# Row 0 of a two-layer graph kernel in two strips, with half blocks of column 0 between them

## What was changed

Row 0 is worked in two strips of 256 nodes. All 16 half blocks of strip 0 come first; the strip is turned and normed by itself, which gives x1 for two of the four tiles of column 0. From then on half blocks (i, 0) of rows 2 to 15 ("A": tiles 0 and 1, both products) are worked between the half blocks of strip 1, and the other halves of those blocks ("B": tiles 2 and 3) follow in steps 1 and 2. The blocks (i, 0) of rows 2 to 15 and the blocks of row 0 are now loaded in two halves of 512 KB each; a strip's half block is read in runs of 256 numbers (1 KB), where a whole block has runs of 8 KB. Blocks taken ahead rise from 12 and 8 (columns 0 and 1) to 14, 13 and 6 (columns 0, 1 and 2). Homes in SBUF for the added rows take the place of one slot: 17 slots in place of 18, and at most 11 kept blocks in place of 12. The A and B events alternate between two PSUM banks, of which one is the second column bank, not yet in use. ScalarE stores the A sums, VectorE adds those of B and E.

```diff
-SLOTS = 18
-KEPT = 12
+SLOTS = 17
+KEPT = 11
-HEAD = {1: 1, 2: 4}
-EARLY_ROWS = {1: 12, 2: 8}
+HEAD = {1: 0, 2: 2, 3: 4}
+FILL = 4
+LATE = 2
+BACK = 3
+EARLY_ROWS = {1: 14, 2: 13, 3: 6}
-XU_AFTER = (2, 4, 6)
+XU_AFTER = (1, 3, 5)
+STRIP = BLK // 2
+HALF = TPB // 2
...
     if k == 0:
-        return [("U", j) for j in range(NB)]
+        strips = [[("S", j, part) for j in range(NB)] for part in range(2)]
+        fore = [("A", i, 0) for i in early_rows(1)]
+        return strips[0] + strips[1][:FILL] + mix(fore[:-LATE], strips[1][FILL:]) + fore[-LATE:]
...
+    aft = [("B", i, 0) for i in early_rows(1)]
+    if k == 1:
+        early = aft[:len(aft) - BACK]
...
     if early:
-        return free[:HEAD[k]] + mix(early, free[HEAD[k]:] + hot[:1] + cold + hot[1:] + spread(band, [("L", k - 1)]))
+        return mix(free[:HEAD[k]], aft[len(aft) - BACK:] if k == 2 else []) + mix(early, free[HEAD[k]:] + hot[:1] + cold + hot[1:] + spread(band, [("L", k - 1)]))
...
-        ahead_more = sb("ahead_more", [P, BLK])
+        ahead_more = sb("ahead_more", [P, 3, BLK])
-        AHEAD_OUT = psum[:, 7, :]
+        AHEAD_OUT = [psum[:, 7, :], COL[1]]
+        STRIPS = [psum[:, n, 0:STRIP] for n in range(2)]
-        ahead_homes = [closing_operands[:, n, :] for n in range(TPB)] + [ahead_more[:, :], agg2[:, PAIRS - 1, :]]
+        ahead_homes = [closing_operands[:, n, :] for n in range(TPB)] + [ahead_more[:, n, :] for n in range(3)]
...
-                sp.dma_start(adj_slots[:, slot], adj[i, j]).then_inc(slot_loaded[slot], 16)
+                tiles = {"fore": slice(0, HALF), "aft": slice(HALF, TPB)}.get(part, slice(0, TPB))
+                nodes = {"strip0": slice(0, STRIP), "strip1": slice(STRIP, BLK)}.get(part, slice(0, BLK))
+                sp.dma_start(adj_slots[:, slot, tiles, nodes],
+                             adj[i, j][:, tiles, nodes]).then_inc(slot_loaded[slot], 16)
...
-            flushed = [0]
-            begun = set()
+            kept_ahead = [0]
             def keep_ahead(i):
                 low = slice(low_half(i) * D, (low_half(i) + 1) * D)
                 up = slice((1 - low_half(i)) * D, (2 - low_half(i)) * D)
-                if i not in begun:
-                    begun.add(i)
-                    act.wait_ge(block_used, ahead_end[flushed[0]])
-                    nc.scalar.copy(up_ahead[i], AHEAD_OUT[up, :]).then_inc(ahead_out, 1)
-                    nc.scalar.copy(agg2[low, i // 2, :], AHEAD_OUT[low, :]).then_inc(ahead_out, 1)
-                flushed[0] += 1
+                bank = AHEAD_OUT[kept_ahead[0] % 2]
+                act.wait_ge(block_used, ahead_end[kept_ahead[0]])
+                nc.scalar.copy(up_ahead[i], bank[up, :]).then_inc(ahead_kept, 1)
+                nc.scalar.copy(agg2[low, i // 2, :], bank[low, :]).then_inc(ahead_kept, 1)
+                kept_ahead[0] += 1
...
-                for ev in events[k]:
-                    if ev[0] == "E":
+                if k == 0:
+                    act.wait_ge(block_used, strip_end)
+                    nc.scalar.copy(agg1[:, 0:STRIP], STRIPS[0]).then_inc(strip_out, 1)
+                    act.wait_ge(strip_var, 1)
+                    nc.scalar.activation(stat[:, 3, 0:HALF], stat[:, 2, 0:HALF], ACT.Sqrt).then_inc(strip_std, 1)
+                    for ev in events[0][:-LATE]:
+                        if ev[0] == "A":
+                            keep_ahead(ev[1])
+                    act.wait_ge(block_used, step_end[0])
+                    nc.scalar.copy(agg1[:, STRIP:BLK], STRIPS[1]).then_inc(up_out, 2)
+                    act.wait_ge(ln_var, 1)
+                    nc.scalar.activation(stat[:, 3, HALF:TPB], stat[:, 2, HALF:TPB], ACT.Sqrt).then_inc(ln_std, 1)
+                    for ev in events[0][-LATE:]:
                         keep_ahead(ev[1])
+                    continue
...
+                elif k in ROWS_AHEAD:
+                    nc.scalar.copy(agg1[low, :], UP[k % 2][low, :]).then_inc(up_out, 1)
...
+            def norm_strip(part):
+                here = slice(part * HALF, (part + 1) * HALF)
+                h = work[:, here, :]
+                agg = NAT[:, part * HALF * D:(part + 1) * HALF * D].rearrange("p (t d) -> p t d", d=D)
+                if part == 0:
+                    dve.wait_ge(xd_ready, 2 * CHUNKS)
+                    dve.wait_ge(strip_turned, 1)
+                else:
+                    dve.wait_ge(strip_x1, 1)
+                    dve.wait_ge(nat_done, 1)
...
+                then(nc.vector.tensor_tensor(lead[:, here], h[:, :, 0], stat[:, 5, here], ALU.mult))
+                nc.vector.tensor_tensor(feats[:, here, D + 1:2 * D], h[:, :, 1:D],
+                                        stat[:, 5, here].unsqueeze(2).to_broadcast([P, HALF, D - 1]),
+                                        ALU.mult).then_inc(x1, 1)
...
             def add_ahead(i):
                 up = slice((1 - low_half(i)) * D, (2 - low_half(i)) * D)
-                if i in begun:
-                    dve.wait_ge(block_used, ahead_end[flushed[0]])
-                    dve.wait_ge(ahead_out, 2 * flushed[0])
-                    nc.vector.tensor_tensor(up_ahead[i], AHEAD_OUT[up, :], up_ahead[i],
-                                            ALU.add).then_inc(ahead_out, 1)
-                    nc.vector.tensor_tensor(agg2[low, i // 2, :], AHEAD_OUT[low, :], agg2[low, i // 2, :],
-                                            ALU.add).then_inc(ahead_out, 1)
-                begun.add(i)
-                flushed[0] += 1
+                n = kept_ahead + added[0]
+                bank = AHEAD_OUT[n % 2 if n < 2 * kept_ahead else 0]
+                dve.wait_ge(block_used, ahead_end[n])
+                dve.wait_ge(ahead_kept, 2 * kept_ahead)
+                if added[0]:
+                    dve.wait_ge(ahead_added, 2 * added[0])
+                nc.vector.tensor_tensor(up_ahead[i], bank[up, :], up_ahead[i], ALU.add).then_inc(ahead_added, 1)
+                nc.vector.tensor_tensor(agg2[low, i // 2, :], bank[low, :], agg2[low, i // 2, :],
+                                        ALU.add).then_inc(ahead_added, 1)
...
+            def strip(v, part):
+                blk = arrived(v)
+                if v.j == 0:
+                    pe.wait_ge(ones_made, 1)
+                if v.j % (NB // CHUNKS) == 0:
+                    pe.wait_ge(xd_ready, 2 * (v.j // (NB // CHUNKS)) + 2)
+                for t in range(TPB):
+                    h = t % 2
+                    done = nc.tensor.matmul(STRIPS[part][h * D:(h + 1) * D, :], feats[:, v.j * TPB + t, 0:D],
+                                            blk[:, t, part * STRIP:(part + 1) * STRIP],
+                                            start=v.j == 0 and t < 2, stop=v.j == NB - 1 and t >= TPB - 2)
+                done.then_inc(block_used, 1)
+            def turn_strip(part):
+                if part == 0:
+                    pe.wait_ge(strip_out, 1)
+                    pe.wait_ge(consts_made, 1)
+                else:
+                    pe.wait_ge(up_out, 2)
+                for c in range(part * HALF, (part + 1) * HALF):
+                    for h in range(2):
+                        nodes = slice(c * P + h * D, c * P + (h + 1) * D)
+                        done = nc.tensor.matmul(NAT[h * D:(h + 1) * D, c * D:(c + 1) * D], agg1[:, nodes],
+                                                ident_two[:, :], start=True, stop=True)
+                done.then_inc(strip_turned if part == 0 else nat_done, 1)
+            kept_ahead = sum(ev[0] == "A" for ev in events[0])
+            begun_with = [None, None]
+            def bank_read(n):
+                if n is None:
+                    return
+                if n < kept_ahead:
+                    pe.wait_ge(ahead_kept, 2 * (n + 1))
+                else:
+                    pe.wait_ge(ahead_added, 2 * (n + 1 - kept_ahead))
+            def ahead_event(v, tiles, inside=None):
+                n = ahead[0]
+                b = n % 2 if n < 2 * kept_ahead else 0
+                blk = arrived(v)
+                bank_read(begun_with[b])
+                bank = AHEAD_OUT[b]
+                low = low_half(v.i)
+                for t in tiles:
+                    nc.tensor.matmul(bank[(1 - low) * D:(2 - low) * D, :], feats[:, v.j * TPB + t, 0:D],
+                                     blk[:, t, :], start=t == tiles[0], stop=t == tiles[-1])
+                    done = nc.tensor.matmul(bank[low * D:(low + 1) * D, :], feats[:, v.j * TPB + t, D:2 * D],
+                                            blk[:, t, :], start=t == tiles[0], stop=t == tiles[-1])
+                    if inside is not None and t == tiles[0]:
+                        turn_strip(inside)
+                done.then_inc(block_used, 1)
+                begun_with[b] = n
+                ahead[0] += 1
...
+            strips_done = events[0].index(("S", NB - 1, 1)) + 1
+            for e, ev in enumerate(events[0]):
+                v = next(use)
+                if ev[0] == "S":
```

(119 more changed lines are left out.)

## The program it belongs to

```python
keep = (u >= 0.1)
x_drop = x * keep / 0.9
x1 = layernorm(x + adj @ x_drop)                  # layer 1, x is 8192 x 64
deg = clip(sum(adj, axis=1) + 1.0, 1.0, None)
h_neigh = (adj @ x1 + x1) / deg                   # layer 2, the same adj
z = relu(concat([x1, h_neigh], axis=1) @ W + b)
out = layernorm(x1 + z / max(norm(z), 1e-12))
```

## Where the time went without the edit

| | before |
|---|---|
| median of 3 runs | 938.57 us (938.37 to 938.66) |
| profiled execution, its own time | 938.61 us |
| span of its trace | 936.8 us |
| TensorE busy | 898.4 us, 96% of the span |
| VectorE / ScalarE / GpSimd busy | 242.0 / 71.4 / 53.6 us |
| mean granted TensorE clock | 0.991 |
| moved by DMA | 353.08 MB, mean 377 GB/s; `adj` in 330 loads of 1024 KB |
| TensorE's waits for loads of `adj` (line 851) | 12.2 us in 14 waits |

### Profiler output for the unedited kernel

How to read it: one execution, slowest core, us unless ns; L and a number is a source line. 1 busy time by engine, 2 the same in 40 slices (tenths; PEclk the granted TensorE clock), 3 DMA queues, 4 the chain that set the end, 5 groups by cost and what they waited for, 6 DMA issues and landing times.

```text
span 936.8 us, 10384 instructions
## 1 busy us (share of the span) xinstructions
PE 898.4 (96%) x4400; PEld 423.6 (45%) x4400; DVE 242.0 (26%) x591; ACT 71.4 (8%) x173; POOL 53.6 (6%) x101
## 2 busy tenths in 40 slices
PE   4789999999999999999999999999999999999994
PEld 1123333343335555455544455444555445556661
DVE  2210012243033131313040121301300303006787
ACT  2111120000000000000000000000000001004332
POOL 1000000000000000000000000000000000001223
PEclk9899999999999999999999999999999999999997
DMA  9999999999999999999999999989989987889991
GB/s 362 421 422 420 422 420 421 420 422 421 417 420 411 392 364 391 370 420 389 358 402 361 423 375 377 367 317 424 359 327 418 396 303 262 312 307 400 421 397 46
DMA packets 50193, 353.08 MB, mean 377 GB/s; under 512 B 5858, under 2 KB 5858, under 8 KB 7906
## 3 DMA queue, kind: packets, MB, share of 16 engines
q1 hardware_dynamic: 48816, 350.51, 93.5%
q10 hardware_dynamic: 1330, 1.90, 0.6%
HBM read 350.29 MB, written 2.10 MB: 376 GB/s over the span
## 4 chain that ended last, share of the span: by engine, by line
PE 90%; DMA 5%; DVE 2%; SPq 1%; ACT 1%; issue 0%; DVEq 0%; ACTq 0%
PE psum L851 40%; PE psum L862 23%; PE psum L906 19%; PE psum L920 4%; PE psum L922 4%; DMA adj_slots<-in_adj 3%; DMA adj_slots<-in_u 2%; PE psum L959 1%; SPq L310 1%; SPq L299 0%; DVE stat L700 0%; DVE feats L727 0%; DVE stat L722 0%; PE psum L876 0%; DVE closing_operands L664 0%
## 5 line engine op out<-in xcount | busy, mean ns | idle before, releaser
L851 PE MATMUL psum<-adj_slots,feats 128*64 128x512 f32 x1888 | 611.4, 599 | 23.2 <-DMA adj_slots<-in_adj 12.2
L906 PE MATMUL psum<-adj_slots,feats 128*64 128x512 f32 x800 | 348.6, 592 | 0.0
L851 PEld LDWEIGHTS psum<-adj_slots,feats 128*64 128x64 f32 x1888 | 213.3, 138 | 262.2 <-issue 233.2
L862 PE MATMUL psum<-adj_slots,feats 128*64 128x512 f32 x1088 | 267.8, 592 | 0.0
L862 PEld LDWEIGHTS psum<-adj_slots,feats 128*64 128x64 f32 x1088 | 128.6, 137 | 98.6 <-issue 76.9
L906 PEld LDWEIGHTS psum<-adj_slots,feats 128*64 128x64 f32 x800 | 100.9, 136 | 87.6 <-issue 87.6
L599 DVE TENSOR_TENSOR agg<-psum,agg 128x512 f32<-128x512 f32 (+1 forms) x50 | 34.5, 691 | 377.9 <-PE psum L862 270.8
L920 PE MATMUL psum<-adj_slots,feats 128*64 128x512 f32 x160 | 72.1, 593 | 0.7 <-DVE feats L581 0.7
L922 PE MATMUL psum<-adj_slots,feats 128*64 128x512 f32 x160 | 72.2, 594 | 0.0
L334 POOL TENSOR_TENSOR adj_slots<-adj_slots,ident 128x128 f32<-128x128 f32 x64 | 27.1, 454 | 787.5 <-PE psum L851 787.5
L440 ACT COPY agg<-psum 64x512 f32<-64x512 f32 x13 | 7.5, 579 | 550.9 <-PE psum L851 446.8
(11 more groups left out here) (77 smaller groups left out, 225.0 us busy)
## 6 DMA issues: line engine op xcount, KB each, us to landing
adj_slots<-in_adj SPq DMA_DIRECT2D x330, 1024.0 KB, 10.8
adj_slots<-in_x SPq DMA_DIRECT2D x4, 512.0 KB, 14.5
adj_slots<-in_u SPq DMA_DIRECT2D x4, 512.0 KB, 15.3
out<-agg ACTq DMA_DIRECT2D x7, 256.0 KB, 6.0
out<-agg SPq DMA_DIRECT2D x1, 256.0 KB, 2.0
w_both<-in_w ACTq DMA_DIRECT2D x2, 16.0 KB, 7.3
w_lead<-in_w ACTq DMA_DIRECT2D x2, 16.0 KB, 8.7
w_both<-in_b ACTq DMA_DIRECT2D x1, 0.2 KB
```

What stands on the lines that cost most here:

```text
L851: yield nc.tensor.matmul(UP[k % 2][h * D:(h + 1) * D, :], feats[:, v.j * TPB + t, 0:D], blk[:, t, :], start=not seen[h], stop=not todo[h])
L862: yield nc.tensor.matmul(bank[h * D:(h + 1) * D, :], feats[:, v.j * TPB + t, D:2 * D], blk[:, t, :], start=not seen[h], stop=last and t == ...
L906: done = nc.tensor.matmul(LOW[k % 2], feats[:, v.j * TPB + t, D:2 * D], adj_slots[:, v.slot, t, :], start=not lows, stop=lows == lows_todo ...
```

## Expected

Loads were taken to bind early (until 237 us before the change), TensorE late. A gain of about 5 us, less 1 to 2.5 us in the closing columns and perhaps 0.5 us for banks, gave 935.2 us, from 930.5 to 940.5 us.

## On the chip

About level: a run takes 0.46% more time than it did.

| | before | after |
|---|---|---|
| median | 938.47 us (938.36 to 938.66, 4 runs) | 942.85 us (942.73 to 943.23, 4 runs) |
| ratio after / before | | 1.0046, 95% interval 1.0034 to 1.0058 |
| span of the trace | 936.8 us | 940.9 us |
| moved by DMA | 353.08 MB | 356.25 MB |

The change makes the kernel slower by 4.4 us, and the spans show 4.1 us of it.

A forecast was written before the change was run, and what follows sets the result against it.

The forecast's parts named there:

- loads set the time early and TensorE later: Whole kernel: loads hold the chain until 55 us and again until 237 us; late in the kernel TensorE is the limit.
- 12.6 MB (x, u and strip 0): Start of the changed kernel: strip 0 needs 12.6 MB and ends near 35 us.
- The 50.9 MB: Through step 1: some 50.9 MB arrive by about 125 us, for 101 us of matmuls.
- strongest way to the other side: 1 KB runs and 256-column matmuls cost over half of whole ones, closing columns wait for loads: near 942 us; slower 0.20.
- its three conditions: 1 KB runs dearer than half, 256-column matmuls dearer than half, closing columns waiting for loads with the lost slot.
- A lag of 23 us when the half blocks of column 0 begin: After strip 0: half blocks begin near 40 us with 17 us of work done, so TensorE lags 23 us.
- 24 to 26 us through step 1: Through step 1 of the changed kernel: TensorE lags 24 to 26 us behind its own work.
- The gain is about 5 us: Whole kernel: gain of about 5 us from smaller early lag and no second hold-up, before terms against it.
- the second hold-up: Before the change, loads bind again until 237 us, with 2 to 3 us lost.
- The second hold-up goes: Steps 2 and 3, with 19 blocks of both products, give slack back, so the hold-up until 237 us goes.
- One block fewer kept gives back 1 to 2.5 us in the closing columns: Closing columns, loads at full rate to 913 us: one added load of 2.5 us may give back 1 to 2.5 us.
- New waits between banks, 0.5 us: New waits between banks may cost another 0.5 us against the gain.

## Afterwards

### Why the prediction was wrong

**Forecast: 935.2 us, 3.4 us faster. Measured: 942.85 us, 4.4 us slower.** The main cause of the measured outcome is that the strips of row 0 are loaded in runs of 1 KB. With the blocks of row 0 laid out so that the same half blocks lie in runs of 4 KB, and nothing else altered, the kernel took 938.9 us, 3.9 us less than the changed kernel and as much as the one before. With the blocks of row 0 cut into such 1 KB halves in the otherwise unchanged kernel, it took 947.35 us, 8.7 us more; cut into halves with runs of 4 KB it took 940.1 us.

**That loads set the time early and TensorE later: right.** The changed kernel's lag grows until row 3 and is then constant at 39.9 us through row 15. All of the loss was made by then. (The lag is the time at which a row ends less the matmul work done until then.)

**The step that failed: loads in halves were priced at the rate of whole blocks.** The forecast priced 12.6 MB (x, u and strip 0) and the bytes of step 1 by 421 to 424 GB/s. In the stretch that holds strips alone the queue moved 348 GB/s with its engines busy throughout, so a half block of a strip cost 1.50 us in place of 1.25 us. For the 32 halves that is 8 us. The 50.9 MB that the forecast had arrive by about 125 us were there at 133.5 us.

The forecast had dear short runs in its strongest way to the other side, with 942 us. That this number is near 942.85 us is in good part luck, since of its three conditions only that one held. The closing columns lost no time. And matmuls of 256 columns need not cost more than half of whole ones: with row 0 in runs of 4 KB, where a strip's half block and the next one of column 0 ran back to back, its four matmuls were done in 0.87 us (59.67 to 60.54 us), and two of 512 columns take 0.86 us.

**"A lag of 23 us when the half blocks of column 0 begin": 30 us.** They began at 47.15 us with 20 half blocks of strips done, which is 20 x 0.858 = 17.2 us of work. Of the 7 us missed, 5 are the 1 KB runs of these half blocks (20 x 0.25 us). By 47.15 us 16.1 MB had been moved, which the unchanged kernel had moved by 41.5 us. The norm did not set this start: it ended at 46.17 us, and TensorE, busy with a strip until 46.8 us, then waited 0.35 us for the load of the first half block. From ScalarE's copy of the strip's sums to the end of the norm it was 5.3 us (40.85 to 46.17 us), where 4 to 5 us were forecast, against 5.4 us for the whole width in the unchanged kernel, so half the width saved next to nothing.

**"24 to 26 us through step 1": 37.8 us.** In step 1 one half block of column 0 now stands beside each block of row 1, where a whole one stood before. Such a pair has 16 records, 3.43 us of matmuls, and 1.57 MB, 3.75 us of loads at 419 GB/s. So loads hold TensorE up until 117.8 us, when 44.3 MB have been moved. The unchanged kernel had moved 44.5 MB at 109.0 us (queue until 117.8 us in the changed kernel, until 109.0 us in the unchanged one):

```profile
DMA packets 22821, 44.34 MB, mean 376 GB/s; under 512 B 1164, under 2 KB 17548, under 8 KB 21373
DMA packets 6675, 44.51 MB, mean 408 GB/s; under 512 B 733, under 2 KB 733, under 8 KB 1757
```

The later rows give none of the 8.8 us between them back, and they turn a gain into the loss: 942.85 less 8.8 is 934 us. That figure is an estimate; no run had the changed order with loads at the old rate. By the same estimate the lag would have been 37.8 less 8.8, or 29 us, still 3 to 5 us above the forecast. That is a second fault: the forecast weighed all bytes of step 1 against all of its work, but the loads bind in its middle. When the hold ends 80 of the 101 us of work are done, and TensorE does the remaining 21 us at full rate (99 records from 118 to 139 us).

**"The gain is about 5 us": not what its terms give.** The forecast put the lag before at some 31 us (32 us by its own row: 62.85 us less 72 matmuls of 0.4292 us) and 2 to 3 us more at the second hold-up, and the lag after at 24 to 26 us. That makes 7 to 10 us and not 5. So that 934 us lies near the forecast of 935.2 us does not bear out its sum.

**Why long runs alone gave the loss back but not the gain.** With row 0 in runs of 4 KB the last hold ended at 114.3 us with 44.9 MB moved, still 4.3 us later than the unchanged kernel had moved as much (110.0 us). By the bytes moved until each time, 1.0 us of this was lost in the first 10 us (239 GB/s in place of 282), 0.9 us between 30 and 40 us, where the rate dipped, and 1.8 us between 40 and 80 us. Packets of 4 KB moved at 410 GB/s in place of 421; half loads with such runs in row 0 of the unchanged kernel cost 1.45 us. What made the slow start and the dip stays open.

**"The second hold-up goes": right.** The wait for loads from 225 to 237 us is gone; steps 2 and 3 now have 19 blocks with both products taken ahead. It gave back less than the wait had cost: the lag still rises by 2.1 us in rows 2 and 3 (37.8 to 39.9 us), where the unchanged kernel's rises by 3.6 us in rows 2 to 5 (32.3 to 35.9 us). With row 0 in runs of 4 KB it rises by 2.1 us as well; what makes it rise is not shown.

**"One block fewer kept gives back 1 to 2.5 us in the closing columns": wrong.** With one slot and one kept block fewer in the otherwise unchanged kernel the time was 938.64 us against 938.63 us. In the changed kernel the last matmuls of the closing columns began 4.07 us later than in the unchanged one, and 4.0 us of that were there when row 15 ended, ahead of them. In the unchanged kernel the loads of the closing columns run at full rate until some 914 us, but the matmuls that use them go on until 922 us, and none of them waits for a load; that they run at full rate did not mean that they bind.

**"New waits between banks, 0.5 us": not the cause.** TensorE's waits show none for the banks; its longest waits in the changed kernel, beside the start, are these (waits by line, us in total, times, longest us; L936 are the strips, L923 blocks of a row for layer 1, L976 half blocks of column 0, L1088 the last products with W):

```profile
PE psum L936 <- DMA adj_slots<-in_adj: 10.5, 13, 3.0
PE psum L1088 <- DVE closing_operands L839: 1.7, 1, 1.7
PE psum L923 <- DMA adj_slots<-in_adj: 1.7, 3, 0.6
PE psum L976 <- DVE feats L653: 0.4, 1, 0.4
```

These waits come from modelled ends of matmuls and are less than what a hold costs: from the end of row 0 to the end of row 1, where the only waits listed are 1.7 us for loads, the lag grew by 5.1 us.

The price of short runs has a place in the Trainium skill too. Its page "DMA: Bandwidth & Descriptors", section "Why small descriptors are slow (HBM only)", says that each packet carries a fixed overhead; the three rates measured here, 348, 410 and 421 GB/s for packets of 1, 4 and 8 KB, agree with that form. The table under "Specifications" on the same page gives 512 B and more as enough for line rate; here 1 KB gave 83% of the rate of 8 KB, and the measurement decides.

### What to carry to other kernels

Where loads bind, splitting a tile by its inner dimension changes the length of the contiguous runs as well as the bytes: look at the packet sizes and the GB/s of the queue, not at the bytes alone, and lay the data out so that each half is contiguous. Sum loads and work within a step, not only at its end: moving work forward into one stretch that waits for loads can leave the next one without work beside its loads. A slot or a kept block can be given up without loss, as it was here, where the trace shows that the engine is the limit while the added loads come.

### What the runs showed of the hardware

The rate of loads from HBM depended on the length of the contiguous runs, at busy DMA engines throughout: 421 GB/s in packets of 8 KB, 410 in 4 KB and 348 in 1 KB. Worked out from these as an estimate, with 16 engines side by side, a packet takes a fixed 9 ns, and its bytes take 302 ns for each 8 KB. 8 KB in one packet take 16 x 8,192 B / 421 GB/s = 311 ns, in eight packets 377 ns, so seven added packets cost 65 ns; two packets of 4 KB then come to 320 ns, as 410 GB/s asks. The DMA share was 1.10 where the queue moved 350 GB/s and 1.02 where it moved 424, so a full share does not show a full rate.
